# Low parts all on VectorE, a turned last product and unrolled blocks in the attention of a four-layer kernel

**Profile.** One profiled execution on the slowest core, in us unless ns is written; L12 is line 12 of the kernel. 1 busy time (PEld: TensorE's weight loads), 2 busy tenths in 40 slices (PEclk: granted clock), 3 DMA queues, 4 the chain that ended last, 5 costly groups with the idle time before them and its releaser, 6 DMA issues.

```text
span 6830.4 us, 124417 instructions
## 1 busy us (share of the span) xinstructions
PE 6428.4 (94%) x37544; PEld 4768.3 (70%) x37544; DVE 4105.4 (60%) x7684; ACT 3938.8 (58%) x7171; POOL 2157.8 (32%) x2444
## 2 busy tenths in 40 slices
PE   7999999999999999999999999999999999999999
PEld 4667956679566885668856688566885668856688
DVE  6763667536675366754577545775457754577545
ACT  5774357643676436764367643676436764367643
POOL 3450234402344023440234402344023441234411
PEclk9999899999999999999899998999989999899998
DMA  0000000000000000000000000000000000000000
GB/s 26 0 0 1 0 26 0 0 1 0 26 0 0 1 0 26 0 0 1 2 24 0 0 1 7 19 0 0 1 8 18 0 1 1 15 11 0 1 1 13
DMA packets 22905, 40.45 MB, mean 6 GB/s; under 512 B 4100, under 2 KB 5900, under 8 KB 22540
## 3 DMA queue, kind: packets, MB, share of 16 engines
q1 hardware_dynamic: 22539, 35.78, 1.6%
HBM read 18.99 MB, written 16.78 MB: 5 GB/s over the span
## 4 chain that ended last, share of the span: by engine, by line
PE 40%; issue 31%; POOL 20%; DVE 5%; ACT 3%; DMA 1%; POOLq 1%; SPq 0%; DVEq 0%; ACTq 0%
POOL PL L1252 19%; PE bank L499 6%; PE bank L607 4%; PE bank L579 4%; PE bank L392 4%; PE bank L618 2%; PE bank L559 2%; PE bank L569 1%; DVE mx L932 1%; PE bank L412 1%; PE bank L467 1%; PE bank L404 1%; POOL X_sb L1245 1%; PE bank L560 1%; PE bank L561 1%
## 5 line engine op out<-in xcount | busy, mean ns | idle before, releaser
L1252 POOL TENSOR_TENSOR PL<-P,PH 128x512 fp32r<-128x512 f32 x1024 | 1396.0, 1363 | 1805.9 <-ACT PH L735 1805.9
L932 DVE TENSOR_REDUCE mx<-bank 128x1 f32<-128x512 f32 x2048 | 1343.0, 683 | 354.8 <-PE bank L326 332.0
L726 ACT ACTIVATE P<-bank 128x512 f32<-128x512 f32 x2048 | 1217.0, 594 | 517.6 <-PE bank L339 490.2
L735 ACT ACTIVATE PH<-P 128x512 fp32r<-128x512 f32 x2048 | 1293.3, 632 | 61.2
L969 DVE TENSOR_TENSOR PL<-P,PH 128x512 fp32r<-128x512 f32 x1024 | 914.4, 893 | 561.3 <-ACT PH L735 554.0
L326 PE MATMUL bank<-PhS,TA 128*128 128x512 f32 x2048 | 786.0, 416 | 107.2 <-DVE mx L932 76.7
L338 PE MATMUL bank<-ThH,PhS 128*128 (+1 forms) x2048 | 824.6, 403 | 39.7 <-ACT P L726 33.6
L375 PE MATMUL bank<-PH,gH 128*65 128x512 f32 x2048 | 823.8, 402 | 21.8 <-POOL PL L1252 17.4
L339 PE MATMUL bank<-ThL,PhA 66*128 (+1 forms) x2048 | 819.3, 400 | 0.0
L377 PE MATMUL bank<-PL,gH 128*65 128x512 f32 x2048 | 811.0, 396 | 0.0
L376 PE MATMUL bank<-PH,gL 128*65 128x512 f32 x2048 | 810.0, 396 | 0.0
(11 more groups left out here) (238 smaller groups left out, 11325.0 us busy)
## 6 DMA issues: line engine op xcount, KB each, us to landing
X_sb<-x SPq DMA_DIRECT2D x64, 256.0 KB, 3.8
out<-oo SPq DMA_DIRECT2D x64, 256.0 KB, 2.9
w<-w SPq DMA_DIRECT2D x1, 576.0 KB
w<-w SPq DMA_DIRECT2D x1, 288.0 KB
wkv<-wkv SPq DMA_DIRECT2D x1, 128.0 KB
lnrow_sb<-lnrow SPq DMA_DIRECT2D x1, 128.0 KB
ident_sb<-ident SPq DMA_DIRECT2D x1, 64.0 KB
wth_sb<-wth SPq DMA_DIRECT2D x1, 64.0 KB
```

The lines of the kernel that those rows point to most:

```text
L726: act.activation(P[:, i % 4, :], psS[i % 2][:, :], ACT.Exp).then_inc(exp_done, 1)
L735: act.activation(PH[:, i % 4, :], P[:, i % 4, :], ACT.Copy).then_inc(ph_done, 1)
L932: v.reduce_max(mx8[:, t, k:k + 1], psA[s % 2][:, :], AX.X).then_inc(a_used, 1)
L1252: pool.tensor_tensor(PL[:, i % 4, :], P[:, i % 4, :], PH[:, i % 4, :].bitcast(f32), ALU.subtract).then_inc(pl_odd, 1)
```

**Starting point.**

| what | value |
|---|---|
| time, median of 3 (lowest, highest) | 6824.84 us (6821.63, 6826.19) |
| the profiled execution, its span | 6832.21 us, 6830.4 us |
| busy over the span: PE, DVE, ACT, POOL | 94%, 60%, 58%, 32% |
| busy from 3550 to 3600 us, inside the attention of the fifth image: PE, DVE, ACT, POOL | 47.85, 37.19, 38.42, 22.01 us |
| granted TensorE clock there, share of full | 1.00 |
| GpSimd's subtraction (L1252), mean | 1363 ns |
| last product (L346) and sum over all partitions (L345), mean of one of their two passes | 641 ns, 591 ns |
| row products (L333), 8 instructions at 3566.91 us | 1.04 us |

**Task.**

```python
def _L0_conv_ref(x, w_theta, w_phi, w_g, w_last):        # x: 8 x 128 x 64 x 64, float32
    xf = x.reshape(B, C, H * W)
    theta = jnp.einsum('kc,bcn->bkn', w_theta, xf)       # 64 x 4096 each
    phi = jnp.einsum('kc,bcn->bkn', w_phi, xf)
    g = jnp.einsum('kc,bcn->bkn', w_g, xf)
    attn = jax.nn.softmax(jnp.einsum('bkn,bkm->bnm', theta, phi), axis=-1)
    y = jnp.einsum('bnm,bkm->bkn', attn, g)
    out = jnp.einsum('ck,bkn->bcn', w_last, y).reshape(B, C, H, W)
    return out + x
...
    x = _L0_conv_ref(x, ...)     # the attention
    x = _L1_conv_ref(x, ...)     # a dilated 3 x 3 convolution, then Fourier products
    x = _L2_conv_ref(x, ...)
    x = _L3_conv_ref(x, ...)
```

**Change tried.** All 32 low parts of a block are subtracted on VectorE, and GpSimd has no part in the blocks. The last product is turned: Y is the stationary side, in four pieces of 128 queries, and w_last, with one more column that picks the sum, is the moving side, so queries lie on partitions and the sum is one column. VectorE takes the reciprocals of four columns, scales by them, TensorE transposes the four pieces back, and VectorE adds them to X. Saving Y moves from step 1 to 3, the products from step 2 to 5, and the other steps have constants of their own. The maximum pass reads ThH where it lies, without the copy TA. The eight blocks are written out, where before six of them ran in a hardware loop of three rounds.

```diff
-Z_STEP = 2
+SAVE_STEP, Z_STEP, SCALE_STEP, BACK_STEP, ADD_STEP = 3, 5, 7, 9, 11
+ZW = C + 2
...
-        wlast, sumsel = sb("wlast", [CB, C]), sb("sumsel", [CB + 1, 128])
+        wlast = sb("wlast", [CB + 1, C + 1])
...
         def blocks(engine, b, one):
-            one(b, 0, 0)
-            plain(engine)
-            with engine.Fori(0, NB // 2 - 1) as j2:
-                one(b, j2 * 2 + 1, 1)
-                one(b, j2 * 2 + 2, 0)
-            one(b, NB - 1, 1)
+            for j in range(NB):
+                one(b, j, j % 2)
+                plain(engine)
...
-            def finish(g):
+            def outputs(g):
                 pe.wait_ge(y_saved, g + 1)
-                pe.wait_ge(upd_ready, g + START)
-                pe.matmul(psQ[:, :], sumsel[:, :], Y[0:CB + 1, :], start=True, stop=True)
-                pe.matmul(psZ[:, :], wlast[:, :], Y[0:CB, :], start=True, stop=True).then_inc(z_ready, 1)
-
-
+                pe.wait_ge(x1_done, g + START)
+                for t in range(4):
+                    last = pe.matmul((psZ, psQ)[t // 2][:, (t % 2) * ZW:(t % 2) * ZW + C + 1], Y[0:CB + 1, t * 128:(t + 1) * 128], wlast[:, :],
+                                     start=True, stop=True)
+                last.then_inc(z_ready, 1)
+
+            def back(g):
+                pe.wait_ge(zs_done, g + 1 + START)
+                for t in range(4):
+                    last = pe.transpose(psZ[:, t * 128:(t + 1) * 128], Zs[:, t, :], ident[:, :])
+                last.then_inc(zt_ready, 1)
 
...
                     if i == Z_STEP and not is_first(j):
-                        finish(g - 1)
+                        outputs(g - 1)
+                    if i == BACK_STEP and not is_first(j):
+                        back(g - 1)
...
-                    pe.wait_ge((pl_even, pl_odd)[i % 2], g * (MC // 2) + (i // 2 + 1) + START)
+                    pe.wait_ge(pl_done, g * MC + (i + 1) + START)
...
             def conv1(b):
                 for r in range(NB):
+                    if r == 1:
+                        outputs(b * NB + (NB - 1))
                     if r == 2:
-                        finish(b * NB + (NB - 1))
+                        back(b * NB + (NB - 1))
...
-                    if i == 1 and not is_first(j):
+                    if i == SAVE_STEP and not is_first(j):
                         save(g - 1, 1 - par)
...
-            def quarter(g, q):
-                v.wait_ge(z_ready, g + 1 + START)
-                v.reciprocal(rec[:, q * 128:(q + 1) * 128], psQ[:, q * 128:(q + 1) * 128]).then_inc(rec_ready, 1)
-
-            def update(g):
-                v.wait_ge(rec_ready, 4 * (g + 1))
-                v.wait_ge(x1_done, g + START)
-                v.tensor_tensor(upd[:, :], psZ[:, :], rec[:, :], ALU.mult).then_inc(upd_ready, 1)
+            def scaled(g):
+                v.wait_ge(z_ready, g + 1)
+                for h in range(2):
+                    last = v.reciprocal(rec[:, 2 * h:2 * h + 2], (psZ, psQ)[h][:, C:C + ZW + 1:ZW])
+                last.then_inc(rec_ready, 1)
+                v.wait_ge(rec_ready, g + 1)
+                for h in range(2):
+                    last = v.tensor_tensor(Zs[:, 2 * h:2 * h + 2, :], (psZ, psQ)[h][:, 0:2 * ZW].rearrange("p (t c) -> p t c", t=2)[:, :, 0:C],
+                                           rep(rec[:, 2 * h:2 * h + 2], 2, C), ALU.mult)
+                last.then_inc(zs_done, 1)
+
+            def add(j, g):
+                v.wait_ge(zt_ready, g + 1)
+                v.tensor_tensor(X[:, columns(j)], psZ[:, :], X[:, columns(j)], ALU.add).then_inc(x1_done, 1)
 
             def one(b, j, par):
                 g = b * NB + j
                 for i in range(MC):
-                    if i == 0 and not is_last(j):
-                        v.tensor_copy(TA[:, 1 - par, :], ThH[:, columns(j + 1)]).then_inc(ta_ready, 1)
-
-                    if i % 2 == 0:
-                        v.wait_ge(ph_done, g * MC + (i + 1))
-                        v.tensor_tensor(PL[:, i % 4, :], P[:, i % 4, :], PH[:, i % 4, :].bitcast(f32), ALU.subtract).then_inc(pl_even, 1)
+                    v.wait_ge(ph_done, g * MC + (i + 1))
+                    v.tensor_tensor(PL[:, i % 4, :], P[:, i % 4, :], PH[:, i % 4, :].bitcast(f32), ALU.subtract).then_inc(pl_done, 1)
                     if not is_last(j):
                         for s in max_steps(i - MAX_LAG):
                             maximum(g + 1, s)
                         if i == ROW_STEP:
                             maxima(g + 1)
-                    if not is_first(j) and i % 2 == 1 and 5 <= i < 13:
-                        quarter(g - 1, (i - 5) // 2)
-                    if i == 13 and not is_first(j):
-                        update(g - 1)
+                    if i == SCALE_STEP and not is_first(j):
+                        scaled(g - 1)
+                    if i == ADD_STEP and not is_first(j):
+                        add(j - 1, g - 1)
                     if is_last(j) and i in PAD_STEPS:
                         padded1(b, PAD_STEPS.index(i))
 
...
-            def add(j, g):
-                pool.wait_ge(upd_ready, g + 1 + START)
-                pool.tensor_tensor(X[:, columns(j)], X[:, columns(j)], upd[:, :], ALU.add).then_inc(x1_done, 1)
-
-            def one(b, j, par):
-                g = b * NB + j
-                for i in range(1, MC, 2):
-
-                    pool.wait_ge(ph_done, g * MC + (i + 1))
-                    pool.tensor_tensor(PL[:, i % 4, :], P[:, i % 4, :], PH[:, i % 4, :].bitcast(f32), ALU.subtract).then_inc(pl_odd, 1)
-                    if i == 17 and not is_first(j):
-                        add(j - 1, g - 1)
-                if is_last(j):
-                    add(j, g)
-
-
...
```

More of the change, by code:

```diff
@@ L118, in build @@
         PhA, at = place("PhA", at, [CB + 2, N], f32r)
-        TA, at = place("TA", at, [128, 2, BW], f32r)
         gH, at = place("gH", at, [128, MC, CB + 1], f32r)
@@ L125, in build @@
         Y, at = place("Y", at, [128, BW])
-        rec, at = place("rec", at, [128, BW])
-        upd, at = place("upd", at, [128, BW])
+        rec, at = place("rec", at, [128, 4])
+        Zs, at = place("Zs", at, [128, 4, C])
         mx8, at = place("mx8", at, [128, 4, NB])
@@ L202, in build @@
         thH_done, phH_done, thL_done, phL_done, phA_done, g_done = [sem(n) for n in ("thH_done", "phH_done", "thL_done", "phL_done", "phA_done", "g_done")]
-        ta_ready, a_ready, a_used, mx_ready, row_ready, row_written = [sem(n) for n in ("ta_ready", "a_ready", "a_used", "mx_ready", "row_ready", "row_written")]
-        s_ready, exp_done, ph_done, pl_even, pl_odd, pv_done, y_saved, z_ready, upd_ready, x1_done = [sem(n) for n in ("s_ready", "exp_done", "ph_done", "pl_even", "pl_odd", "pv_done", "y_saved", "z_ready", "upd_ready", "x1_done")]
+        a_ready, a_used, mx_ready, row_ready, row_written = [sem(n) for n in ("a_ready", "a_used", "mx_ready", "row_ready", "row_written")]
+        s_ready, exp_done, ph_done, pl_done, pv_done, y_saved, z_ready, zs_done, zt_ready, x1_done = [sem(n) for n in ("s_ready", "exp_done", "ph_done", "pl_done", "pv_done", "y_saved", "z_ready", "zs_done", "zt_ready", "x1_done")]
         minus_set = sem("minus_set")
@@ L223, in build @@
         out_sem = [sem("out0"), sem("out1")]
-        started = [t_done, pv_done, pl_even, pl_odd, z_ready, x1_done, a_ready, upd_ready, s1_done, y_done, z_done, s3_ready, s1_ready, o_done, *out_sem]
+        started = [t_done, pv_done, pl_done, x1_done, a_ready, zs_done, s1_done, y_done, z_done, s3_ready, s1_ready, o_done, *out_sem]
         block = ctx.enter_context(nc.Block())
@@ L230, in plain @@
             engine.nop(nofuse=True)
-        weights = [(ident, "ident"), (wth2, "wth2"), (wph2, "wph2"), (wg, "wg"), (wlast, "wlast"), (sumsel, "sumsel"),
+        weights = [(ident, "ident"), (wth2, "wth2"), (wph2, "wph2"), (wg, "wg"), (wlast, "wlast"),
                    (w1, "w1"), (bn, "bn"), (cgp, "cgp"), (tauc, "tauc"), (eyecg, "eyecg"), (w2t, "w2t"),
@@ L268, in blocks @@
         def blocks(engine, b, one):
-            one(b, 0, 0)
-            plain(engine)
-            with engine.Fori(0, NB // 2 - 1) as j2:
-                one(b, j2 * 2 + 1, 1)
-                one(b, j2 * 2 + 2, 0)
-            one(b, NB - 1, 1)
+            for j in range(NB):
+                one(b, j, j % 2)
+                plain(engine)
         def is_first(j):
-            return isinstance(j, int) and j == 0
+            return j == 0
         def is_last(j):
-            return isinstance(j, int) and j == NB - 1
+            return j == NB - 1
         def columns(j):
-            return slice(j * BW, (j + 1) * BW) if isinstance(j, int) else bass.ds(j * BW, BW)
+            return slice(j * BW, (j + 1) * BW)
         @block.tensor
@@ L295, in prep @@
                     pe.matmul(bank[k % 2][:, :], wth2[:, :], xk, start=True, stop=True).then_inc(th_ready, 1)
-                    if k == 1:
-                        pe.wait_ge(ta_ready, b * NB + 1)
```

(36 more changed lines are left out.)

**Forecast.** TensorE was taken as the limit: a floor near 47.8 us and 1.5 us of waits gave 49.4 us a block, 2.2 less. 123 us over 56 blocks plus 12 us elsewhere gave 6825 - 135 = 6690 us, range 6620 to 6775.

**After the run.** New time over old: 0.9666, so faster.

| kernel | median of the fast runs | ratio to the kernel before, 95% interval |
|---|---|---|
| before | 6825.17 us (6821.63 to 6826.19, 4 runs) | 1 |
| after | 6596.69 us (6589.54 to 6603.96, 4 runs) | 0.9666 [0.9649, 0.9683] |

The account below looks back on a forecast made before the run.

Parts of the forecast that it names:

- TensorE's floor near 47.8 us a block, its extra work nearly even: Layer 0 attention block: 192 matmuls need 44.7 us, products about 3; eight narrow products for two wide ones nearly even.
- 1.5 us of leftover waits: Layer 0 attention block: 1.5 us of waits allowed, with TensorE staying the limit, but closely.
- 49.4 forecast: Time of a layer 0 attention block after the change: 49.4 us, 2.2 less than before.
- First reason: the low parts leave GpSimd and the collision goes: Layer 0 blocks: VectorE's subtraction, averaging 899 ns, loses its excess from colliding with GpSimd's, with starts 0.60 us apart.
- Second reason: narrow reciprocals: VectorE, per block: four reciprocals of 946 ns become two; with scaling and addition 1.6 us in place of 4.5.
- the 42 forecast: VectorE's work per block: 32 x 0.60 + 32 x 0.64 us plus some 2.5 us of small work, 42 us.
- Third reason: the save of Y two chunks later: ScalarE's save at step 3 instead of 1 loses its 1.26 us wait for the previous block's last product.
- 123 us over 56 blocks and 12 us for the last block and the head of layer 1: Gain: 2.2 us in each of 56 blocks with maximum passes, 123 us; some 1.5 us per image elsewhere, 12.
- The rival, VectorE as the new limit: VectorE, holding every low part and maximum, becomes the limit; blocks grow half a microsecond, about 6855 us; slower 0.05.

**Why the prediction was wrong.**

The direction was right and the gain was forecast at 135 us where 228.5 were measured (6825.17 to 6596.69 us). A block below is one of the eight stretches of 512 queries in an image's attention; it took 51.6 us before and 47.6 after.

**The main cause** is the turned last product. Done alone in the kernel before, it took 165 us away (6831.3 to 6666.5 us); put back alone to its wide form in the kernel after, it cost 158. A trace of it alone shows two terms per block. Four reciprocals of 946 ns on 128 x 128, which stood ahead of the maxima in VectorE's queue, became two of 156 ns on 128 x 2, and TensorE's waits fell from 4.5 to 2.9 us, those directly ahead of a maximum pass from 1.9 to 0.1. And TensorE's own work fell by 1.0 us, from 47.1 to 46.1. The block became 49.0 us. Done alone, turning also moved the addition to X from GpSimd to VectorE; in the pair that cost 158 us the addition is on VectorE on both sides, so that move is not what pays. How the gain is shared between the reciprocals and TensorE's shorter work was not separated by a run. "VectorE: DVE Perf Modes" in the Trainium skill says, section "Walkthrough: the 8-slice pipeline in each mode", that the reciprocal runs as an iterative division with a repeat count of 8. The traces agree in kind: from 155 ns for 2 columns to 946 ns for 128 a column costs 6.3 ns, and from 419 ns for 256 columns to 683 ns for 512 a column of a two-input operation costs 1.0.

Step by step:

- *TensorE's floor near 47.8 us a block, its extra work nearly even.* This is the step that failed. The floor was a sum of 192 matmuls at 0.233 us and "about 3 us" of products, and the exchange of two wide products for narrow ones was put at nothing. The exchange saved 0.9 to 1.0 us a block: the four passes of the two wide products stood 0.43 to 0.53 us apart, 2.0 us in all, while eight narrow products with 129 columns, 0.11 us apart, took 0.8 us of TensorE's time and the four transposes, which the prediction left out, 0.35. With the 15th percentile of each distance as TensorE's work the floor after is 46.1 and the term was 1.7 us too high, over the 48 blocks 1 to 6 of the eight images 82 us of the missing 93; with the median it is 46.9, and the term was 0.9 too high, 42 us.
- *1.5 us of leftover waits.* Measured 1.4 with the 15th percentile and 0.6 with the median. Floor and waits together are firm: 47.6 us a block, for 49.4 forecast. How the missing 1.8 us divide beyond the 0.9 to 1.0 of the exchange depends on the percentile and stays open.
- *First reason: the low parts leave GpSimd and the collision goes.* The mechanism is there: every subtraction of VectorE that took over 1 us ended 0.55 us after one of GpSimd's, and 16 useless subtractions a block on GpSimd cost the kernel after 327 us. But as a reason for the gain it was mis-sized. Moved alone in the kernel before, all low parts on VectorE changed nothing (ratio 1.0001). The time lost to collisions fell from 3.6 to 0.6 us a block, but 16 more subtractions came into a queue that still held the reciprocals: 44.8 us of VectorE a block instead of 38.7. In the kernel after, putting the odd ones back on GpSimd costs 137 us. It is a part that pays only beside the others. "SBUF — State Buffer" in the Trainium skill, section "Who interferes with whom", says that a VectorE instruction with two SBUF inputs contends with a GpSimd one that reads SBUF, that the shared port pair is an exclusive lock, and that the order of issue decides who blocks. These traces agree: VectorE as the second ended 0.55 us after GpSimd's end, GpSimd as the second took 1.77 us for 1.29, and the maximum out of PSUM took 679 ns beside a busy GpSimd.
- *Second reason: narrow reciprocals.* Right, and with the product's turning it was the larger one; the sum gave it no time of its own, only VectorE's 4.5 us turned to 1.6. VectorE's busy time after, 42.1 us a block, is the 42 forecast.
- *Third reason: the save of Y two chunks later.* Right: with the save alone put back to its old step the kernel took 6645.7 us, 45 more once the kernel before beside it (6829.0) is allowed for, with a wait of 1.25 us ahead of each save; a block was 0.8 us longer.
- *123 us over 56 blocks and 12 us for the last block and the head of layer 1.* The seventh of these blocks, an image's first, gained only 0.6 us, as no product of a block before runs in it. The last block and the head of the convolution gained 4.8 us an image, 38 us in all, not 12.
- *The rival, VectorE as the new limit.* It did not come: VectorE is busy 42.1 of 47.6 us. With the wide product it came in part: VectorE was busy 44.7 of a block's 51.0 us, and TensorE waited 2.1 us ahead of maximum passes.

There is no one division of the 228.5 us. Counted from the kernel before, turning the product is 165 and the low parts are 0; undone one at a time in the kernel after, the product is 158, the low parts 137 and the save's place 45, together 340. Turning the product and the save's place leave some 18 us, a remainder and not a measurement, for the low parts together with the blocks written out and the copy TA left out, which were not taken apart. In the two traces with the early save, the change from one block to the next (the first two chunks) took 4.00 us with the hardware loop and 4.01 us written out, so there the loop had cost nothing.

**What to carry to other kernels.**

Where two engines look free in the shares, look at what stands ahead of the critical instruction in the queue: four reciprocals of 0.95 us on copies of the same sum stood ahead of the maxima here, and with the sum as a column on partitions they take 0.3 us together. Don't move work off GpSimd for the collision alone while the other queue has no room, and don't put two-input VectorE work beside GpSimd reads whose order of start you don't control. When a floor is summed, take the distance between starts for each kind of instruction, narrow and wide, instead of one round number: the exchange called nearly even was worth 0.9 to 1.0 us of TensorE's 47 a block, half or more of the miss there.

**What the runs showed that was not expected.**

- The collision is regular: 4.0 slow subtractions a block in the kernel before, 6.2 in the kernel after with the odd low parts on GpSimd, 3.0 with the turned product alone, 12 with the useless work on GpSimd and 1.0 where GpSimd only adds to X. Every one ended 0.55 us after an end of GpSimd's, nearly all in the same chunks of every block from 1 to 6.
- A few collisions by themselves need not cost TensorE time ahead of a maximum pass. In the kernel before it waited there 0.8 us in chunk 11 and 1.0 us in chunk 15 of a block, and at the place read a reciprocal of 0.95 us and a subtraction of 1.49 us stood ahead of the maxima. With the turned product alone three subtractions of 1.1 to 1.75 us a block remain, and those waits are 0.1 us in all; with 6.2 slow subtractions and narrow reciprocals they are 2.2 us.
- Parts don't add. The low parts are worth 0 us in the kernel before and 137 us in the kernel after; a kernel with the turned product, the late save, the blocks written out, no copy TA and GpSimd's half of the low parts (6739.7 us) is slower than one with the turned product alone (6666.5 us).
